# Dropping the zeros products between TensorE's steps, with a new table of the four engines' orders

## The chip, the cores and the metric

The kernel runs on the 8 cores of one Trainium2 chip. Each core takes 2 of the 16 sequences and computes them whole; the cores exchange nothing. The metric is the device time of the slowest core, in microseconds.

## What is computed

Two pre-norm decoder layers, in float32, on `x` of 16 x 128 x 128. A layer adds three blocks to `x`, each on the layer-normalized `x`: a causal self-attention with 16 heads, a cross-attention on a context of 120 rows of 96, and a feed-forward block that chooses experts. In layer 0 these are an attention with a slope by distance, a cross-attention with heads of 8 and an MLP behind it, and 16 experts of which 2 are chosen, with a shared one. In layer 1: an attention whose values are scaled by a gate, a cross-attention with heads of 64, and 4 experts of which 1 is chosen, with a normalization of its own.

The experts of layer 0 work in hyperbolic space. A token's state passes through its two chosen experts and the shared one in turn, and after each it is divided by a length:

```python
        def _lresnet(x, y, w):
            z = x + w * y
            inner = -z[..., :1] ** 2 + jnp.sum(z[..., 1:] ** 2, -1, keepdims=True)
            return jnp.sqrt(C) * z / jnp.sqrt(jnp.clip(-inner, EPS))
```

## The kernel before

A core's two sequences are two slots, 0 and 1. Each slot has its own buffers in SBUF and four PSUM banks of its own; tile names in the rows below end in the slot's number where the program has one per slot. Each engine has a list of steps for a sequence (the dictionaries that the `steps` functions return), the same for both slots. A string of zeros and ones per engine, in `ORDER`, says from which slot the next step is taken: it weaves two fixed lists into one stream, and `walk` writes that stream out. Engines meet through semaphores, one per giving engine and slot. A step that needs a result waits for its count, and every later step of that engine, of the other slot too, stands behind it.

The places that the change and the prediction touch:

- `keep_warm` (L932 to L936) is a step of TensorE. It waits for what its caller names, then multiplies a tile of zeros, 128 x 512 in bfloat16, as often as `KEEP_WARM` says for the place and the slot. The result lands in a bank that is written anew later; nobody reads it. `e.warm0`, `e.warm1` and `e.warm2` wait for the first, second and third "inner" of their slot, `x4.warm` for "var4"; the waits don't depend on the counts. Before anything else TensorE does seven more such products (L905).
- The end of layer 0's experts, on VectorE: L791 to L798 (step 0), L758 to L808 (the second output and its products), L812 to L820 (step 1), L824 to L828 (step 2), L832 (the residual sum). L791, L816 and L824 give the three "inner"s, and GpSimd answers each with a power (L328). L753 makes the shared expert's output out of TensorE's L1121 to L1124.
- The third attention, of layer 1: the statistics (L601 to L607), GpSimd's power (L318), `x4.norm` (L614), TensorE's turning of the rows (L926), ScalarE's copy with gain and bias (L390), the projection `a2.proj` (L942 to L949, five products of two records each but the last), `k_by_head` on VectorE (L634), the causal masks (L967), the scores (L995), VectorE's maxima and differences (L646, L648, L649), the transposes (L1005) and the sums of values (L1023). Masks and scores wait for L634 of their slot.
- Layer 1's feed-forward: TensorE's router product (L1193), the spread of the chosen expert (L1203), the experts' products (L1215 with L1217) and the outputs (L1222, L1225).

Of the kernel before, what the change touches and what calls it, by code (L numbers as in the profile page):

```python
# [106 lines left out]
def nth(n, name, k=0):  # L107

    names = SIGNALS[GIVER[name]]
    at = [i for i, other in enumerate(names) if other == name][k]  # L110
    return n // SLOTS * len(names) + at + 1
# [1 line left out]

KEEP_WARM = {'start': (7, 8), 'x0.proj': (1, 0), 'step0': (3, 5), 'step1': (1, 5), 'step2': (1, 2), 'x4': (1, 3), 'x5': (0, 1), 'x6': (0, 0), 'f.flip': (0, 1), 'f.out': (1, 1)}


ORDER = {
    "pool": "010101001000010111110101011001",  # L120
    "act": "010011000000010111010110011011110000001011110110101001001101100101101010010011011001001100000101"
           "111110100100110011000101011011001010101111",
    "dve": "010101000011110000011110100011110100011010001110010101011001000101001011011101001011101000111100"
           "00000100101111111100000011111100001111",
    "pe": "001101000011110000001001110100101011010111011000001101101101010100110101010100111010001101010011"
           "0000100011101101110000100100111101011001101101010001010001110000110010110011011100111111",
}


# [17 lines left out]
def decoder(nc, x, ctx, wts, rows, c16, c32, out):  # L147
# [6 lines left out]
    with ExitStack() as stack:  # L154
# [746 lines left out]
        def _(pe):  # L901
            ident = k32("ident")
            pe.wait_ge(warm, 1)
            for _ in range(KEEP_WARM["start"][0]):
                pe.matmul(b[SLOTS - 1][BANKS - 1], zeros[:, 0:128], zeros[:, :], start=True, stop=True)  # L905
# [14 lines left out]
            def steps(n):  # L920
# [11 lines left out]
                def keep_warm(at, *after):  # L932
                    for name, k in after:
                        pe.wait_ge(ev[name][s], nth(n, name, k))
                    for _ in range(KEEP_WARM[at][n]):
                        pe.matmul(b[s][0], zeros[:, 0:128], zeros[:, :], start=True, stop=True)  # L936
# [486 lines left out]
```

## Time and profile before

| | us |
|---|---|
| median of 3 runs | 137.58 (137.49 to 138.53) |
| the profiled execution | 137.55 |
| its span on the slowest core, core 0 | 135.7 |
| spans of the eight cores | 133.3 to 135.7 |
| busy: TensorE, VectorE, ScalarE, GpSimd | 116.7, 94.9, 73.6, 24.7 |

The span is the time from a core's first to its last instruction; all stretches below are counted from its start. A busy TensorE is not TensorE at its best: its products overlap, and a record of a product is longer than the time by which it holds the next one. The clock of TensorE has two levels here, 1.2 and 2.4 GHz; the granted clock gives its mean over a stretch as a share of 2.4 GHz.

### The profile page before, as it was taken

The numbers are of one execution on the slowest core, as the hardware profiler recorded it, in microseconds if no ns is written. First come the engines' busy times: TensorE is split into PE (matmuls) and PEld (weight loads), VectorE is DVE, ScalarE is ACT, GpSimd is POOL, SyncE is SP. The second block draws the span as 40 slices with busy tenths as digits, with TensorE's granted clock in tenths as the row PEclk, the third lists the DMA queues.
The fourth block names the chain that finished last, engine by engine and source line by source line (L and its number), as shares of the span: only waits on it lengthen the run. The fifth ranks groups of instructions, "written<-read, shape, count | busy, mean of one in ns | idle before, by whom it ended". The sixth has DMA issues, their size and how long they took to land.

```text
span 135.7 us, 2834 instructions; the slowest of 8 cores (133.3 to 135.7 us)
## 1 busy us (share of the span) xinstructions
PE 116.7 (86%) x1059; PEld 88.1 (65%) x1063; DVE 94.9 (70%) x319; ACT 73.6 (54%) x232; POOL 24.7 (18%) x51
## 2 busy tenths in 40 slices
PE   6699799997998999998957879988898788999960
PEld 2283467764685689897843426565796686898950
DVE  3744997579934475999899999893569977354421
ACT  3130777537984699834090308484499999423110
POOL 3307300110001100013635354101100001021101
PEclk9999999999999999999999999999999999999996
DMA  3999999920000000000000000000000000000000
GB/s 92 222 269 288 367 280 304 304 57 2 0 0 5 0 0 0 0 5 0 0 2 0 0 5 0 0 0 5 0 0 2 0 5 0 0 7 0 19 0 19
DMA packets 2701, 7.67 MB, mean 57 GB/s; under 512 B 432, under 2 KB 1696, under 8 KB 2336
## 3 DMA queue, kind: packets, MB, share of 16 engines
q1 hardware_dynamic: 2688, 7.50, 18.8%
q8 instruction: 8, 0.13, 0.4%
q14 instruction: 5, 0.04, 0.1%
HBM read 7.03 MB, written 0.13 MB: 53 GB/s over the span
## 4 chain that ended last, share of the span: by engine, by line
PE 36%; DVE 31%; ACT 17%; issue 8%; POOL 2%; DMA 2%; POOLq 0%; DVEq 0%
ACT big L448 6%; DVE big L649 5%; DVE top L648 4%; PE banks L1005 3%; DVE big L723 3%; PE banks L995 3%; PE banks L1145 3%; PE banks L1186 3%; PE banks L1023 3%; PE banks L1179 2%; DMA first<-x_dram 2%; PE banks L1215 2%; ACT big L420 2%; PE banks L1150 2%; PE banks L967 2%
## 5 line engine op out<-in xcount | busy, mean ns | idle before, releaser
L318 POOL TENSOR_TENSOR rstd<-variance,powers 128x1 f32<-128x1 f32 x14 | 7.8, 555 | 77.1 <-DVE variance L609 75.6
L420 ACT ACTIVATE big<-banks 128x512 f32<-128x512 f32 (+1 forms) x24 | 13.5, 599 | 2.9 <-PE banks L1005 2.6
L1005 PE MATMUL banks<-first,big 128*128 128x128 f32 (+1 forms) x96 | 13.8, 279 | 1.1 <-ACT big L413 0.7
L648 DVE TENSOR_REDUCE top<-banks 128x4 f32<-128x512 f32 (+1 forms) x18 | 12.1, 672 | 2.7 <-PE banks L995 2.7
L1005 PEld LDWEIGHTS banks<-first,big 128*128 128x128 f32 (+1 forms) x96 | 10.5, 140 | 5.2 <-ACT big L413 2.0
L649 DVE TENSOR_TENSOR big<-banks,top 128x512 f32<-128x512 f32 (+1 forms) x18 | 12.2, 680 | 0.6
L448 ACT ACTIVATE big<-banks,top 128x120 f32<-128x120 f32 x32 | 11.5, 469 | 0.0
L448 ACT ACTIVATION_READ_ACCUMULATOR big<-banks,top 128x1 f32 x32 | 9.6, 317 | 0.0
L413 ACT ACTIVATE big<-banks,top 128x128 f32<-128x128 f32 (+1 forms) x24 | 6.8, 370 | 4.3 <-DVE top L646 4.3
L1093 PEld LDWEIGHTS banks<-xT,weights 128*128 128x128 f32 x64 | 8.4, 192 | 0.6 <-issue 0.3
L1215 PE MATMUL banks<-big,weights 128*128 128x128 f32 x64 | 8.4, 280 | 0.2 <-DVE big L869 0.2
L1093 PE MATMUL banks<-xT,weights 128*128 128x128 f32 x64 | 8.4, 275 | 0.0
L1023 PE MATMUL banks<-big,v_ones 128*32 128x128 f32 (+1 forms) x192 | 7.7, 279 | 0.7 <-ACT big L420 0.5
L1215 PEld LDWEIGHTS banks<-big,weights 128*128 128x128 f32 x64 | 7.8, 192 | 0.5 <-DVE big L869 0.4
L322 POOL TENSOR_TENSOR small<-small,powers 128x3 f32<-128x3 f32 (+2 forms) x6 | 4.6, 778 | 18.7 <-DVE small L748 13.4
L1135 PE MATMUL banks<-weights,big 128*128 128x128 f32 x64 | 7.9, 278 | 0.0
L1135 PEld LDWEIGHTS banks<-weights,big 128*128 128x128 f32 x64 | 7.5, 192 | 0.2
L936 PE MATMUL banks<-zeros 128*128 128x512 bf16 x20 | 5.7, 393 | 2.0 <-DVE small L824 0.8
L995 PE MATMUL banks<-k_by_head,q_heads 32*128 32x512 f32 (+1 forms) x48 | 6.5, 613 | 0.5 <-ACT q_heads L400 0.5
L1023 PEld LDWEIGHTS banks<-big,v_ones 128*32 128x32 f32 (+1 forms) x192 | 4.5, 109 | 3.1 <-ACT big L420 2.2
L539 ACT ACTIVATE big<-banks 128x128 f32<-128x128 f32 (+1 forms) x6 | 1.9, 312 | 8.3 <-PE banks L1217 8.3
L614 DVE TENSOR_SCALAR xn<-res,mean_var,rstd 128x128 f32<-128x128 f32 x10 | 3.5, 345 | 3.7 <-POOL rstd L318 3.7
(224 smaller groups left out, 275.5 us busy)
## 6 DMA issues: line engine op xcount, KB each, us to landing
weights<-weights_dram SPq DMA_DIRECT2D x1, 1801.0 KB, 13.9
weights<-weights_dram SPq DMA_DIRECT2D x1, 1410.0 KB, 20.8
weights<-weights_dram SPq DMA_DIRECT2D x2, 512.0 KB, 15.6
weights<-weights_dram SPq DMA_DIRECT2D x1, 768.0 KB, 10.5
weights<-weights_dram SPq DMA_DIRECT2D x1, 449.5 KB, 6.5
row_parts<-dense_part_ SPq DMA_DIRECT2D x3, 112.2 KB, 15.3
weights<-weights_dram SPq DMA_DIRECT2D x1, 259.0 KB, 14.3
weights<-weights_dram SPq DMA_DIRECT2D x1, 256.0 KB, 3.6
```

The costliest lines, as they stand in the source:

```text
L318: pool.tensor_tensor(rstd[s][:, :], var[s][:, :], minus_half, ALU.pow).then_inc(ev[f"rstd{k}"][s], 1)
L413: ins = act.activation(shifted[s][:, keys * h:keys * h + keys], b[s][g][:, at:at + keys], ACT.Identity, bias=top[s][:, h:h + 1])
L420: act.activation(probs[s][0:keys, 4 * T * g:4 * T * g + 4 * T], b[s][g][0:keys, :], ACT.Exp, scale=scale)\
L448: ins = act.activation(probs[s][:, C * h:C * h + C], b[s][g][:, at:at + C], ACT.Exp, bias=top[s][:, h:h + 1], accum_out=rsum[s][:, h:h + 1])
L648: link(dve.tensor_reduce(largest, sc, AX.X, ALU.max))
L649: dve.tensor_tensor(shifted[s][:, 4 * keys * g:4 * keys * g + 4 * keys].rearrange("p (j t) -> p j t", j=4), sc, largest.unsqueeze(2).to_br ...
L995: pe.matmul(b[s][g][:, 0:4 * keys], qq[s][rows_, :], kx[s][rows_, 0:4 * keys], start=(a == 1), stop=True).then_inc(ev[f"scores{a}"][s], 1)
L1005: last = pe.transpose(b[s][g][0:keys, T * j:T * j + T], shifted[s][:, at:at + keys], ident)
L1023: last = pe.matmul(b[s][2 * half][VW * j:VW * j + VW, 0:T], vv[s][0:keys, VW * h - VW // 2 * r:VW * h - VW // 2 * r + VW], probs[s][0:keys ...
L1093: last = pe.matmul(b[s][k][:, 128 * c:128 * c + 128], w(2, name)[:, at:at + 128], xT[s][:, :], start=False, stop=(c == 3))
L1135: last = pe.matmul(to, kept[s][:, 1024 * j + 128 * c:1024 * j + 128 * c + 128], w(2, "w2")[:, 128 * c:128 * c + 128], start=False, stop=(c ...
L1215: pe.matmul(to, w(5, "w1")[:, FI * e + 128 * c:FI * e + 128 * c + 128], fT[s][:, T * e:T * e + T], start=(e == 0), stop=False)
```

## The change

All counts of `KEEP_WARM` but two become 0; `start` and `x0.proj` stay. (`f.out` is asked for by no step.) `keep_warm` itself stays as it is, with its waits. And all four strings of `ORDER` are new.

```diff
-KEEP_WARM = {'start': (7, 8), 'x0.proj': (1, 0), 'step0': (3, 5), 'step1': (1, 5), 'step2': (1, 2), 'x4': (1, 3), 'x5': (0, 1), 'x6': (0, 0), 'f.flip': (0, 1), 'f.out': (1, 1)}
+KEEP_WARM = {'start': (7, 8), 'x0.proj': (1, 0), 'step0': (0, 0), 'step1': (0, 0), 'step2': (0, 0), 'x4': (0, 0), 'x5': (0, 0), 'x6': (0, 0), 'f.flip': (0, 0), 'f.out': (0, 0)}
...
 ORDER = {
-    "pool": "010101001000010111110101011001",
...
+    "pool": "010101001000011011110101001101",
...
```

What the strings move, at the two places that matter below. TensorE, before, from the end of slot 1's second outputs (L1135) to slot 0's masks (`banks0` is slot 0's PSUM, `weights3` the third attention's weights):

```order
L1135 MATMUL banks1<-weights2,big1 128x128 x3
L936 MATMUL banks1<-zeros 128x512 [waits dve_done1]
L936 MATMUL banks1<-zeros 128x512 x4
L936 MATMUL banks0<-zeros 128x512 [waits dve_done0]
L926 MATMUL banks0<-first,xn0 128x128 [waits dve_done0]
L942 MATMUL banks0<-xT0,weights3 128x128 [waits act_done0,w_loaded3]
L943 MATMUL banks0<-xT0,weights3 128x128
L948 MATMUL banks0<-weights3,xT0 128x130
L949 MATMUL banks0<-row_parts,const16 128x130
L967 MATMUL banks0<-const16 128x512 x2
L936 MATMUL banks1<-zeros 128x512 [waits dve_done1]
L936 MATMUL banks1<-zeros 128x512 x4
```

And the same place of the changed kernel:

```order
L1135 MATMUL banks1<-weights2,big1 128x128 x3
L926 MATMUL banks0<-first,xn0 128x128 [waits dve_done0,dve_done1]
L942 MATMUL banks0<-xT0,weights3 128x128 [waits act_done0,w_loaded3,dve_done1]
L943 MATMUL banks0<-xT0,weights3 128x128
L948 MATMUL banks0<-weights3,xT0 128x130
L949 MATMUL banks0<-row_parts,const16 128x130
L967 MATMUL banks0<-const16 128x512 [waits dve_done1]
L967 MATMUL banks0<-const16 128x512
```

The zeros are gone. Their waits for slot 1's VectorE (`dve_done1`) stand now at slot 0's own instructions: that for the first "inner" at L926, that for the second, which stood behind the projection, at its first product L942, and that for the third at the first mask. In the same way the shared expert's output of slot 1 (L1121) now stands behind `e.warm1` of slot 0 and its wait, instead of ahead of it.

VectorE, a piece of the difference, from slot 1's residual sum to slot 0's first softmax pair. (`res1` and `xn1` are slot 1's, `k_by_head0` and `top0` slot 0's. In the kernel before, L634 of `k_by_head0` stands some rows higher, between L820 and L824 of slot 1.)

```order
 L832 SCALAR_TENSOR_TENSOR res1<-z1,small1,res1 128x128 [waits pool_done1,dve_order1]
-L601 BN_STATS stats0_1<-res1 128x6 [waits dve_order1]
+L634 SCALAR_TENSOR_TENSOR k_by_head0<-banks0,weights3,first 128x512 [waits pe_done0,w_loaded3,dve_order1]
+L601 BN_STATS stats0_1<-res1 128x6
 L592 MEMSET pad1 128x1 [waits dve_order1]
 L603 BN_AGGR mean_var0_1<-stats0_1 128x2
 L607 TENSOR_SCALAR variance1<-mean_var0_1 128x1 [waits dve_order1]
-L648 TENSOR_REDUCE top0<-banks0 128x4 [waits pe_done0]
-L649 TENSOR_TENSOR big0<-banks0,top0 128x512 [waits dve_order0]
 L614 TENSOR_SCALAR xn1<-res1,mean_var0_1,rstd1 128x128 [waits pool_done1]
+L648 TENSOR_REDUCE top0<-banks0 128x4 [waits pe_done0]
+L649 TENSOR_TENSOR big0<-banks0,top0 128x512 [waits dve_order0]
```

Slot 0's `k_by_head` moves behind steps 2 and the residual sum of slot 1, and slot 0's first maximum and difference move behind slot 1's normalization.

Elsewhere: in the first attention slot 1's second and third block of four transposes (L1005) go ahead of slot 0's turning back (L1031) on TensorE; in the second, slot 1's first block goes ahead of slot 0's sums of values (L1023); at the end slot 1's router product (L1193) goes ahead of slot 0's first output products (L1222, L1225), and on ScalarE its copy (L383) ahead of slot 0's first gelu. ScalarE's table load of slot 0 (L530) moves behind slot 1's squares (L493). The rest exchanges neighbours.

## Rows read from the trace of the kernel before

**Rows 1.** Windows: length, busy PE, PEld, DVE, ACT, POOL; granted clock, DMA.
```profile
62.00:82.00 20.00, 15.70 (x103) 10.19 (x103) 18.18 (x85) 6.40 (x24) 9.41 (x17) 1.00 0.00 1
```
**Rows 2.** The page's costliest groups: count, busy us, mean ns, idle before.
```profile
L936 PE MATMUL banks<-zeros 128*128 128x512 bf16 x20 | 5.7, 393 | 2.0 <-DVE small L824 0.8
```
**Rows 3.** Timeline of PE, 55 to 90 us: start, duration, instruction, idle before.
```profile
70.04 2.00 PE L1135 MATMUL banks<-weights,big 128*128 128x128 f32 x16
...
72.37 1.47 PE L936 MATMUL banks<-zeros 128*128 128x512 bf16 x6 [0.33 <-DVE small L791]
74.01 0.33 PE L926 MATMUL banks<-first,xn 128*128 128x128 f32 x1 [0.17 <-DVE xn L614]
75.04 0.46 PE L942 MATMUL banks<-xT,weights 128*128 128x128 f32 x2 [0.70 <-ACT xT L390]
```
**Rows 4.** Timeline of DVE, 56 to 100 us.
```profile
68.28 0.22 DVE L816 TENSOR_SCALAR small<-small 128x1 f32<-128x1 f32 x1
...
73.87 0.28 DVE L758 TENSOR_TENSOR big<-banks,extra 128x128 f32<-128x128 f32 x1
...
75.82 0.21 DVE L816 TENSOR_SCALAR small<-small 128x1 f32<-128x1 f32 x1
...
76.76 0.75 DVE L634 SCALAR_TENSOR_TENSOR k_by_head<-banks,weights,first 128x512 f32<-128x512 f32 x1
77.42 0.20 DVE L824 TENSOR_SCALAR small<-small 128x1 f32<-128x1 f32 x1
...
78.40 0.35 DVE L832 SCALAR_TENSOR_TENSOR res<-z,small,res 128x128 f32<-128x128 f32 x1
...
79.40 0.68 DVE L648 TENSOR_REDUCE top<-banks 128x4 f32<-128x512 f32 x1
...
80.73 0.34 DVE L614 TENSOR_SCALAR xn<-res,mean_var,rstd 128x128 f32<-128x128 f32 x1
...
83.04 0.75 DVE L634 SCALAR_TENSOR_TENSOR k_by_head<-banks,weights,first 128x512 f32<-128x512 f32 x1
...
85.56 0.69 DVE L648 TENSOR_REDUCE top<-banks 128x4 f32<-128x512 f32 x1 [0.45 <-PE banks L995]
```
**Rows 5.** Timeline of POOL, 56 to 100 us.
```profile
77.71 0.59 POOL L328 TENSOR_TENSOR small<-small,powers 128x1 f32<-128x1 f32 x1 [1.05 <-DVE small L824]
79.56 0.55 POOL L318 TENSOR_TENSOR rstd<-variance,powers 128x1 f32<-128x1 f32 x1 [1.27 <-DVE variance L607]
```
**Rows 6.** Timeline of PE, 55 to 90 us, slot 1's projection and scores.
```profile
82.01 0.49 PE L942 MATMUL banks<-xT,weights 128*128 128x128 f32 x2
...
84.41 1.14 PE L995 MATMUL banks<-k_by_head,q_heads 32*128 32x512 f32 x8
```
**Rows 7.** Windows: core 7, PE alone (two rows), then core 0, all engines.
```profile
130.00:131.00 1.00, 0.11 (x1) 1.00 0.00 0
131.00:132.00 1.00, 0.00 (x0) 0.88 0.00 0
...
133.00:134.00 1.00, 0.00 (x0) 0.00 (x0) 0.35 (x1) 0.00 (x0) 0.00 (x0) 0.77 0.00 0
```
**Rows 8.** The chain of waits (two rows), then the timeline of PE, first turns.
```profile
8.52 0.43 PE banks L943 x2
...
82.49 0.22 PE banks L943 x2
...
11.10 1.03 PE L995 MATMUL banks<-k_by_head,q_heads 32*128 32x512 f32 x8
```
**Rows 9.** Timeline of PE: the first attention, then the end of the kernel.
```profile
21.93 0.32 PE L1036 MATMUL banks<-first,xn 128*128 128x128 f32 x1
...
122.96 0.28 PE L1193 MATMUL banks<-weights,centred_T 128*128 128x4 f32 x2
...
124.14 0.22 PE L1217 MATMUL banks<-masksT,row_parts 128*128 128x128 bf16 x1
...
124.41 0.40 PE L1203 MATMUL banks<-const,masks 128*128 128x128 bf16 x4
```

## What the change will do, predicted from these rows

> **What bounds the kernel now.** I read the windows of the stages first. In the stretch from 62 to 82 us, where the experts stage of both slots ends and the third attention begins, VectorE works 18.18 of 20 us and TensorE 15.70 [rows 1]. The chain of waits runs there through VectorE's many small instructions, GpSimd's powers and ScalarE; it comes to TensorE only when slot 1's normalized rows are turned, behind L614 at 80.73 [rows 4]. TensorE sets the end in other stages, above all after 116 us. The products that go away are the group at L936: 20 of its 24 are on record, 5.7 us of busy time [rows 2]. One of the 24 stays (in front of slot 0's first projection), so 23 go, 21 of them in the stretch above. The reader is to see that they lie in time in which TensorE has nothing else to do: the six at 72.37 end at 73.84, and the next real work (L926, 74.01) waits not for them but for VectorE's L614 [rows 3]. Taking them away gives the chain nothing.
>
> **What is removed, and what stays.** The counts fall to zero, but `keep_warm` still waits. A wait with no product behind it holds the next instruction of TensorE's queue, and the new table puts other instructions there. Before, slot 0's projection (L942) began at 75.04 [rows 3]. Now it stands behind a wait for slot 1's second "inner", which VectorE gives with L816, at 75.82 + 0.22 = 76.04 [rows 4]. Its five products take some 0.96 us at full clock, so now 76.1 to 77.05. Behind it are ScalarE's copies of q and v and VectorE's k_by_head.
>
> **VectorE's order at 76 us.** Before, k_by_head of slot 0 (L634) ran at 76.76, ahead of L824 of slot 1 at 77.42: it holds VectorE for 0.66 [rows 4]. Now L824 runs at 76.76. GpSimd's last power (L328) then begins at 77.05 instead of 77.71 and ends at 77.64, and L832 runs at 77.74 instead of 78.40 [rows 4, 5]. But k_by_head now comes behind L832, whose 0.35 and the hand-over put it at 78.12; it ends at 78.87. (The projection at 77.05 is in time.) Its 0.66 eats the 0.66 won, so slot 1's statistics come when they did, and GpSimd's rstd is ready at 79.56 + 0.55 = 80.11 as before [rows 5]. Slot 1 wins only this: L614 no longer stands behind slot 0's first softmax pair, which began at 79.40, and runs at 80.17 instead of 80.73.
>
> Slot 0 pays. From the end of k_by_head to VectorE's first L648 lie the masks (L967) and the scores (L995): for slot 1 now 83.04 + 0.75 = 83.79 to 85.56, or 1.77 us [rows 4]. For slot 0 that gives 78.87 + 1.77 = 80.64, against 79.40. From there to slot 1's k_by_head VectorE needed 83.04 - 79.40 = 3.64 with L614 between (0.25), so 3.39 without it: 84.03 instead of 83.04, **0.99 later**. Slot 1's projection doesn't hold that up: it follows slot 0's first four transposes, which wait for the first softmax pair (80.64 + 1.41 = 82.05), so it runs at 82.55 instead of 82.01 and ends at 83.5 [rows 6]. Behind k_by_head stand slot 1's scores and the four pairs of its softmax, and everything up to 98 us waits for these. I take **+1.0**; between 0 (if the gap of 0.45 before 85.56 and others take it up) and 1.24 (all that slot 0 loses).
>
> **The clock.** The 21 products leave gaps. TensorE's work in the new order, at full clock: the shared expert's output of slot 1 (L1121 and on), now behind slot 0's second "inner", from 68.28 + 0.22 = 68.5 on; the second outputs of slot 1, now ending at 72.04 [rows 3], at best 0.2 sooner; one transpose of 0.33 at 74.01; the projection from 76.1. In the 4.1 to 4.3 us before 76.1 it works 0.33. The granted clock of this stretch is 1.00 now [rows 1]. At the kernel's end the same trace shows an idle TensorE: on core 7 it works the first 0.11 of the window from 130, and the window from 131 has a clock of 0.88, so the fall to 0.5 (1.2 GHz) came at 131.76, 1.65 us later; on core 0 the window from 133 has 0.77, a fall at 133.54, 2.4 us after its last product [rows 7]. The other six lie between. So I expect the fall on every core by 76 us, on some before 72. The Trainium skill ("TensorE: Matmul & The Clock Gate", section "Why this matters for your kernels") warns of idle gaps between bursts of products in mid-kernel; its row there names only a gap longer than the longest whole one here (from the second outputs to the transpose at 74.01), so by that row the clock would stay and the sum be without the next term. The trace's end speaks against it.
>
> What it costs: a pair of projection records takes 0.43 at half clock (8.52 us, in the first turns) and 0.22 at full [rows 8]. The second outputs of slot 1 would take 4 us instead of 2, to about 73.8, and VectorE asks for them at 73.87 [rows 4]: hidden, just. The projection takes 1.9 from 76.1, to 78.0, and k_by_head comes at 78.12: hidden, just. Then nothing hides it: the two masks cost 0.43 more, and the 1.15 us from the scores' start to VectorE (84.41 to 85.56 [rows 4, 6]) cost between nothing more and as much again. I take two thirds, 0.77, since part of it is handing over. Together **+1.2**. From 76.1 on TensorE is busy almost without a break at half clock; in its first turns the clock was at half at 8.52 and back by 11.10, where eight records of the scores take 1.03, as at 84.41 [rows 6, 8]. So I expect it back by about 82 us. If it isn't, slot 1's transposes, projection, masks and scores (0.45 + 0.95 + 0.62 + 1.15) double too, less the 0.53 by which the projection was early: some 2.6 more at most, and I count 2. So the clock costs from 0 to 3.2.
>
> **The other moves.** In the first attention slot 1's second and third block of transposes go ahead of slot 0's turning back, so slot 0's L1036, at 21.93 now, comes some 0.2 later and its chain with it; in the second attention a block of four transposes goes ahead of slot 0's sums of values: 0.1. Together +0.3, between 0 and 0.9 (both blocks whole, at the 0.45 that four transposes hold TensorE). At the end slot 1's router product (122.96) goes ahead of a bias and four products, 0.54 earlier; but the eight of L1215 still stand ahead of L1203 and end at 124.2 (the L1217 behind them starts at 124.14), so of the 124.41 only 0.2 is won [rows 9]: **-0.2**, between 0 and -0.54. The moves on ScalarE exchange neighbours inside busy stretches, and take slot 0's table load to where ScalarE waits for L926 (74.01); I count them at nothing, and uncovered they are within the bounds above.
>
> **Sum.** The profiled execution took 137.55, of which its span is 135.7; the median of the runs is 137.58, so the base is the same. 137.55 + 0.3 + 1.0 + 1.2 - 0.2 = 139.85, which I give as **139.8**.
>
> **Rivals.**
> *The clock stays up.* The longest whole gap, 2.2 us, is no longer than the longest that the end shows before a fall, and the transpose at 74.01 breaks the idle time. Then 137.55 + 0.3 + 1.0 - 0.2 = 138.65. Against it: eight cores of eight fell within 2.4 us.
> *The clock stays down longer*, into slot 1's projection and scores: 141.8. For it: slot 1's projection waits behind slot 0's transposes, another idle piece at half clock.
> *Everything hides.* VectorE's lost microsecond is taken up before 98 us by its waits, and only small terms of both signs are left: 137.5. Against it: those waits are for the very chain that is late.
> *Faster.* Slot 1 ends the kernel, and the new order favours it: L614 0.56 earlier, the router product 0.54 earlier. If slot 0's delay does not reach slot 1, 137.55 - 1.1 = 136.45. It decides where VectorE begins slot 0's first softmax pair: by 79.65, and slot 1's k_by_head is where it was; I have 80.64.
>
> **How the numbers follow.** Forecast 0.50 (its own range 138.9 to 141.0), clock up 0.20, clock down longer 0.10, hidden 0.12, faster 0.08. A measurement of this kernel tells about 1% from no change, 136.2 to 138.95. Faster by more: 0.06. Slower: most of the forecast (0.46), the longer fall (0.10) and a little of the others: 0.58. Within: 0.36. The range 137.4 to 141.4 leaves out the faster case, half of the longer fall and the edge of the hidden one, under 0.2.
>
> **What would show it.** Right: in windows of 70 to 82 us of the changed kernel a granted clock of 0.5 on most cores; L943 of slot 0 at 0.43 a pair; slot 0's k_by_head behind L832; from slot 1's L816 to its k_by_head about 9.4 us at half clock, 8.2 at full (83.04 - 75.82 = 7.2 now). A clock of 1.00 throughout: the first rival. Slot 1's L816 itself later by more than 0.3: the second outputs were not hidden. Wrong altogether: from slot 1's L816 to slot 0's first L648 no more than the 3.6 us of now (75.82 to 79.40), for then neither large term exists.

## The result, and the profile after

The changed kernel takes 139.48 us (median; 139.39 to 151.87), the kernel before beside it 137.54: a ratio of 1.0122, interval 1.0076 to 1.0169. Measured again later (E9, below) it took 139.55 against 137.61, ratio 1.0143 (1.0116 to 1.0170). So it is **slower by 1.4%** by the medians, 1.94 us in both comparisons. The profiled execution took 139.56 us with a span of 137.7 on core 1, against 137.55 and 135.7. The ratios leave out executions in which one half of the chip runs over 1% behind the other, such as the one of 151.87 here; E4 below loses four of its seven by that, so both its ratio and the median over all seven are given.

The windows of the changed kernel, the columns as in [rows 1]: first the stretch of 20 us, then pieces of it on core 1 and on core 3.

```profile
62.00:82.00 20.00, 12.97 (x80) 8.79 (x78) 16.05 (x81) 6.17 (x22) 9.33 (x17) 0.84 0.00 0
...
74.00:76.00 2.00, 0.30 (x1) 0.14 (x1) 1.83 (x13) 0.46 (x1) 0.55 (x1) 0.87 0.00 0
76.00:78.00 2.00, 1.90 (x8) 1.64 (x9) 1.73 (x9) 0.60 (x4) 1.14 (x2) 0.50 0.00 0
...
80.00:82.00 2.00, 2.00 (x9) 0.50 (x9) 0.35 (x1) 0.00 (x0) 1.73 (x5) 0.50 0.00 0
82.00:84.00 2.00, 0.92 (x8) 0.62 (x6) 1.94 (x4) 0.46 (x1) 0.06 (x1) 0.92 0.00 0
...
72.00:74.00 2.00, 0.31 (x2) 0.12 (x2) 1.82 (x14) 0.48 (x2) 0.58 (x2) 0.57 0.00 0
...
78.00:80.00 2.00, 1.80 (x9) 0.41 (x9) 0.78 (x2) 0.16 (x1) 1.64 (x4) 0.73 0.00 0
```

The granted clock of the 20 us is 0.84; it was 1.00 [rows 1]. The mean of a window gives the moment: on core 1, 0.87 over 74 to 76 means half clock for the last 0.52 us, so a fall at 75.5; 0.92 over 82 to 84 means half clock for the first 0.3, so a return at 82.3. On core 3 the same reading gives 72.3 and 79.1. The other six lie between: all eight cores fell.

TensorE's timeline on core 1, answering to [rows 3, 6], with the end of the kernel for [rows 9]:

```profile
74.11 0.30 PE L926 MATMUL banks<-first,xn 128*128 128x128 f32 x1 [2.53 <-DVE xn L614]
76.10 0.79 PE L942 MATMUL banks<-xT,weights 128*128 128x128 f32 x2 [1.68 <-DVE big L817]
76.68 0.63 PE L943 MATMUL banks<-xT,weights 128*128 128x128 f32 x2
...
77.66 1.06 PE L967 MATMUL banks<-const 128*128 128x512 bf16 x2
78.96 1.03 PE L967 MATMUL banks<-const 128*128 128x512 bf16 x2 [0.24 <-DVE k_by_head L634]
79.92 2.09 PE L995 MATMUL banks<-k_by_head,q_heads 32*128 32x512 f32 x8
81.94 0.47 PE L926 MATMUL banks<-first,xn 128*128 128x128 f32 x1
...
125.38 0.27 PE L926 MATMUL banks<-first,xn 128*128 128x128 f32 x1
125.49 1.06 PE L1215 MATMUL banks<-big,weights 128*128 128x128 f32 x8
126.44 0.39 PE L1203 MATMUL banks<-const,masks 128*128 128x128 bf16 x4
```

The zeros' six products before 74.01 are gone, and 2.53 us of idle time stand there. The projection (L942) waits for slot 1's second "inner", which L816 gives (the view names L817, which comes right behind it). The scores of slot 0 take 2.09 instead of 1.14. Slot 1's transpose at 81.94 follows them without a gap; this matters below.

VectorE's timeline on core 1, answering to [rows 4], with the last L628 of the kernel:

```profile
75.83 0.21 DVE L816 TENSOR_SCALAR small<-small 128x1 f32<-128x1 f32 x1
...
77.76 0.35 DVE L832 SCALAR_TENSOR_TENSOR res<-z,small,res 128x128 f32<-128x128 f32 x1
78.15 0.75 DVE L634 SCALAR_TENSOR_TENSOR k_by_head<-banks,weights,first 128x512 f32<-128x512 f32 x1
...
80.17 0.35 DVE L614 TENSOR_SCALAR xn<-res,mean_var,rstd 128x128 f32<-128x128 f32 x1 [0.66 <-POOL rstd L318]
82.03 0.69 DVE L648 TENSOR_REDUCE top<-banks 128x4 f32<-128x512 f32 x1 [1.51 <-PE banks L995]
...
85.28 0.74 DVE L634 SCALAR_TENSOR_TENSOR k_by_head<-banks,weights,first 128x512 f32<-128x512 f32 x1
...
87.78 0.69 DVE L648 TENSOR_REDUCE top<-banks 128x4 f32<-128x512 f32 x1 [0.43 <-PE banks L995]
...
135.05 0.35 DVE L628 SCALAR_TENSOR_TENSOR xl<-xn,rstd,y_state 128x128 f32<-128x128 f32 x1 [0.54 <-POOL rstd L318]
```

Slot 1's L816 comes at 75.83, where it was at 75.82 [rows 4]: up to here nothing is lost. (Over the eight cores it comes from 73.39 to 75.83; before, from 73.36 to 75.82.) Slot 1's `k_by_head` comes at 85.28 instead of 83.04, **2.24 later**, and 2.22 are still there at the next L648 (87.78 against 85.56 [rows 4]). From the L816 to the last L628 it is 59.22 us; before it was 57.21, by the last L628 of that kernel on core 0:

```profile
133.03 0.35 DVE L628 SCALAR_TENSOR_TENSOR xl<-xn,rstd,y_state 128x128 f32<-128x128 f32 x1 [0.54 <-POOL rstd L318]
```

The 2.01 between them is the difference of the spans. All the lost time is between 76 and 85 us.

The sum of the prediction holds two causes in this stretch, VectorE's order and the clock. Both changed at once, so the trace alone can't part them.

### The profile page after: what moved, and what is told of

It reads as the page before. It is cut to its first block, busy times and chain, and to the rows that moved or that the text cites. A ratio compares the mean times of both kernels' runs of the same rounds, so it can differ in the third digit from the quotient of the medians.

```text
span 137.7 us, 2797 instructions; the slowest of 8 cores (135.3 to 137.7 us)
## 1 busy us (share of the span) xinstructions
PE 114.8 (83%) x1040; PEld 87.1 (63%) x1040; DVE 95.0 (69%) x319; ACT 74.0 (54%) x232; POOL 24.7 (18%) x51
## 4 chain that ended last, share of the span: by engine, by line
PE 37%; DVE 30%; ACT 18%; issue 8%; DMA 2%; POOL 2%; POOLq 0%; DVEq 0%
ACT big L448 6%; PE banks L995 4%; DVE big L649 4%; DVE top L648 4%; DVE big L723 4%; PE banks L1005 3%; PE banks L1145 3%; PE banks L1186 3%; PE banks L1215 3%; PE banks L1179 2%; PE banks L967 2%; DMA first<-x_dram 2%; PE banks L1023 2%; ACT big L420 2%; PE banks L1150 2%
## 5 line engine op out<-in xcount | busy, mean ns | idle before, releaser
L1005 PE MATMUL banks<-first,big 128*128 128x128 f32 (+1 forms) x96 | 13.9, 280 | 2.7 <-DVE big L649 2.0
L1005 PEld LDWEIGHTS banks<-first,big 128*128 128x128 f32 (+1 forms) x96 | 10.4, 140 | 7.4 <-DVE big L649 3.9
L648 DVE TENSOR_REDUCE top<-banks 128x4 f32<-128x512 f32 (+1 forms) x18 | 12.1, 672 | 4.1 <-PE banks L995 4.1
L649 DVE TENSOR_TENSOR big<-banks,top 128x512 f32<-128x512 f32 (+1 forms) x18 | 12.2, 680 | 0.6
L1215 PE MATMUL banks<-big,weights 128*128 128x128 f32 x64 | 8.4, 280 | 0.2 <-DVE big L869 0.2
L1215 PEld LDWEIGHTS banks<-big,weights 128*128 128x128 f32 x64 | 7.8, 192 | 0.4 <-DVE big L869 0.3
L1135 PE MATMUL banks<-weights,big 128*128 128x128 f32 x64 | 7.9, 278 | 0.0
L995 PE MATMUL banks<-k_by_head,q_heads 32*128 32x512 f32 (+1 forms) x48 | 7.5, 696 | 0.5 <-ACT q_heads L400 0.5
L1023 PE MATMUL banks<-big,v_ones 128*32 128x128 f32 (+1 forms) x192 | 7.5, 278 | 0.4 <-ACT big L420 0.3
L1135 PEld LDWEIGHTS banks<-weights,big 128*128 128x128 f32 x64 | 7.5, 192 | 0.0
L926 PE MATMUL banks<-first,xn 128*128 128x128 f32 x12 | 4.0, 331 | 3.9 <-DVE xn L614 3.8
L926 PEld LDWEIGHTS banks<-first,xn 128*128 128x128 f32 x12 | 1.9, 158 | 7.6 <-DVE xn L614 3.9
L967 PE MATMUL banks<-const 128*128 128x512 bf16 x16 | 6.2, 488 | 0.4 <-DVE k_by_head L634 0.4
L614 DVE TENSOR_SCALAR xn<-res,mean_var,rstd 128x128 f32<-128x128 f32 x10 | 3.4, 345 | 4.4 <-POOL rstd L318 4.3
```

Of the source, the lines that this page charges most:

```text
L648: link(dve.tensor_reduce(largest, sc, AX.X, ALU.max))
L649: dve.tensor_tensor(shifted[s][:, 4 * keys * g:4 * keys * g + 4 * keys].rearrange("p (j t) -> p j t", j=4), sc, largest.unsqueeze(2).to_br ...
L967: pe.matmul(b[s][g].rearrange("p (j t) -> p j t", j=4), k16("ident"), k16("causal").unsqueeze(1).to_broadcast([128, 4, T]), start=True, st ...
L995: pe.matmul(b[s][g][:, 0:4 * keys], qq[s][rows_, :], kx[s][rows_, 0:4 * keys], start=(a == 1), stop=True).then_inc(ev[f"scores{a}"][s], 1)
L1005: last = pe.transpose(b[s][g][0:keys, T * j:T * j + T], shifted[s][:, at:at + keys], ident)
L1023: last = pe.matmul(b[s][2 * half][VW * j:VW * j + VW, 0:T], vv[s][0:keys, VW * h - VW // 2 * r:VW * h - VW // 2 * r + VW], probs[s][0:keys ...
```

## Experiments

**E1, the products alone.** The order of before with the counts of the change:

```diff
-'step0': (3, 5), 'step1': (1, 5), 'step2': (1, 2), 'x4': (1, 3), 'x5': (0, 1), 'f.flip': (0, 1)
+'step0': (0, 0), 'step1': (0, 0), 'step2': (0, 0), 'x4': (0, 0), 'x5': (0, 0), 'f.flip': (0, 0)
```

> The order of before, with the 23 products gone; the waits of keep_warm stay, at the places of before. No output depends on a zeros product. Theory (two sums: the order at 76 us +1.0, the clock +1.2, the end -0.2): only the clock is left, 137.55 + 1.2 = 138.8 us (138.3 to 139.3), the granted clock at 0.5 somewhere between 72 and 82 us on every core, slot 0's first L648 later than 79.40 by 1 us or more. Rival 'all of it is the clock': as the changed kernel, 139.5. Rival 'all of it is the order': 137.5, with the clock at 0.5 or not.

140.18 us (139.34 to 140.94; before 137.43), ratio 1.0175 (1.0147 to 1.0202): +2.75, more than the whole change. No theory had that. Windows of core 0, then of core 2, and below them TensorE's timeline on core 0:

```profile
82.00:86.00 4.00, 3.69 (x16) 3.09 (x17) 2.95 (x6) 2.58 (x9) 0.56 (x2) 0.50 0.02 4
86.00:90.00 4.00, 4.00 (x27) 2.17 (x29) 2.17 (x4) 1.07 (x2) 1.09 (x3) 0.75 0.00 0
...
78.00:82.00 4.00, 2.16 (x13) 0.84 (x13) 3.64 (x12) 0.12 (x1) 2.46 (x6) 0.93 0.00 0
82.00:86.00 4.00, 4.00 (x23) 2.92 (x21) 3.04 (x5) 2.86 (x10) 1.51 (x5) 0.61 0.00 0
```
```profile
78.38 2.09 PE L995 MATMUL banks<-k_by_head,q_heads 32*128 32x512 f32 x8
82.31 0.45 PE L926 MATMUL banks<-first,xn 128*128 128x128 f32 x1 [1.83 <-DVE xn L614]
...
86.57 1.06 PE L967 MATMUL banks<-const 128*128 128x512 bf16 x2
```

On core 0 the clock stays at half until 88 (0.75 over 86 to 90). On core 2 it is back for most of 78 to 82 and then falls a second time, to 85.1 (0.61 over 82 to 86: half clock for 3.1 of the 4 us). On both, slot 1's projection and masks run at half clock too, on core 2 those of the last pair not. What stands before this is an idle piece of 1.83 us behind slot 0's scores: in the order of before, slot 1's L614 runs on VectorE only behind slot 0's first softmax pair, and TensorE waits for it. In the changed kernel L614 is ahead of that pair, and TensorE has no such gap (81.94 above). All eight cores of E1 have that piece, 1.83 or 1.84 us long; on four of them (1, 5, 6 and 7) the clock was back by 81 and stayed. The slowest core sets the time, so the price of the clock depends on the order.

**E2, eight products back.** The changed kernel with

```diff
-'step0': (0, 0)
+'step0': (0, 8)
```

> The changed kernel with eight of the 23 products put back, all at one place: slot 1's step0, where TensorE waits for VectorE after the second outputs (72 to 74 us), so that none stands ahead of real work. Theory of two sums: the clock stays at 1.00 from 62 to 82 us, and only the order's cost is left: 137.55 + 1.0 - 0.2 = 138.35 us; slot 0's k_by_head stays at about 78.1, its first L648 at 80.6 (82.03 in the changed kernel). Rival 'all of it is the clock': 137.4. Rival 'all of it is the order': 139.5 with the clock at 1.00.

140.87 us (140.55 to 141.15), ratio 1.0244 (1.0221 to 1.0267): slower than with none. TensorE on core 5:

```profile
75.53 0.49 PE L942 MATMUL banks<-xT,weights 128*128 128x128 f32 x2 [1.63 <-DVE big L817]
...
78.38 1.03 PE L967 MATMUL banks<-const 128*128 128x512 bf16 x2 [1.30 <-DVE k_by_head L634]
79.34 2.09 PE L995 MATMUL banks<-k_by_head,q_heads 32*128 32x512 f32 x8
...
85.23 1.06 PE L967 MATMUL banks<-const 128*128 128x512 bf16 x2
```

The eight did keep the projection at full clock on this core (0.49 instead of 0.79). But the gaps of 1.63 and 1.30 are still there, and on seven of eight cores the clock fell in the second of them, between 75.9 and 77.6 us, later than without the eight, and was back only at 86.1 to 87.8. Slot 0's scores meet it all the same (2.09), and now slot 1's masks do as well (1.06 at 85.23; 0.59 in the changed kernel). The run says nothing on the order's price, for which it was meant.

**E3, the empty waits gone.** The changed kernel with

```diff
 def keep_warm(at, *after):
+    if not KEEP_WARM[at][n]:
+        return
```

> The changed kernel, where a keep_warm without products waits for nothing either, so that slot 0's projection (L942) no longer stands behind slot 1's second inner (L816, 75.8 us). Theory: the projection starts some 1 us earlier (about 75.1), still at half clock, but k_by_head of slot 0 stands behind L832 on VectorE at 78.1 all the same, so the time stays: 139.4 us (139.1 to 139.7). Rival 'the empty waits make the loss': L634 and the first L648 a microsecond earlier, 138.4.

140.78 us (140.42 to 141.60), ratio 1.0243 (1.0216 to 1.0271): 1.3 slower than the changed kernel, a miss. TensorE and VectorE on core 0 (the lines from L934 on stand two further down):

```profile
73.60 0.47 PE L926 MATMUL banks<-first,xn 128*128 128x128 f32 x1 [4.87 <-DVE xn L614]
74.77 0.77 PE L944 MATMUL banks<-xT,weights 128*128 128x128 f32 x2 [0.70 <-ACT xT L390]
...
78.54 1.03 PE L969 MATMUL banks<-const 128*128 128x512 bf16 x2 [1.18 <-DVE k_by_head L634]
```
```profile
77.73 0.75 DVE L634 SCALAR_TENSOR_TENSOR k_by_head<-banks,weights,first 128x512 f32<-128x512 f32 x1
...
85.63 0.75 DVE L634 SCALAR_TENSOR_TENSOR k_by_head<-banks,weights,first 128x512 f32<-128x512 f32 x1 [0.68 <-PE banks L951]
```

The step that was expected is there: on this core L816 is at 75.41, the projection begins 0.64 ahead of it (0.27 behind it in the changed kernel), and slot 0's `k_by_head` comes 2.32 behind it, as in the changed kernel (78.15 - 75.83). The empty waits delay nothing that counts. But they also spread TensorE's work: without them slot 1's second outputs go at 66.7 instead of 69.6, and the idle piece grows from 2.53 to 4.87 us. And since the projection comes earlier but `k_by_head` doesn't, TensorE now stands idle for 1.18 ahead of the last pair of masks, where it was 0.24 in the changed kernel. On six cores the clock then stays at half until 86 to 88, and slot 1's `k_by_head` waits 0.68 for a projection at half clock. Which of the two longer gaps keeps the clock down is not shown.

**E4, the place at 76 us undone, no products.** The changed kernel's steps in VectorE's string (slot, then step):

```diff
 1:e.step1
+0:a2.kx
 1:e.step2
 1:e.end
-0:a2.kx
 1:x4.stats
+0:a2.shift0
 1:x4.norm
-0:a2.shift0
```

and in TensorE's string:

```diff
 0:e.warm0
-0:e.warm1
 1:e.sides
+0:e.warm1
 0:e.warm2
 1:e.outB
-0:x4.warm
 1:e.warm0
+0:x4.warm
 0:x4.flip
-1:e.warm1
 0:a2.proj
-1:e.warm2
 0:a2.bias
+1:e.warm1
 0:a2.mask3
 0:a2.mask2
 0:a2.scores
+1:e.warm2
 1:x4.warm
```

> The changed kernel (no products) with the order of before at one place only: VectorE's k_by_head and shift of slot 0 between slot 1's last steps, and TensorE's stretch from slot 0's first keep_warm of the experts to slot 1's x4.warm; all other moves stay. Theory of two sums: the order's +1.0 goes, the clock's +1.2 and the end's -0.2 stay: 138.5 us. Rival 'all of it is the clock': 139.5. Rival 'all of it is the order at this place': 137.4. Against the kernel with the order of before throughout it should be 0.2 faster (the end).

Runs from 137.82 to 140.89, median 140.06; the ratio, of three of the seven (137.82, 138.71, 138.94), is 1.0074 (1.0044 to 1.0105). The three lie about the theory's 138.5, the other four above the rival's 139.5: within such a scatter no theory is chosen. Its profile shows the same idle piece as E1 (1.84 behind slot 0's scores) and half clock until 85.7 to 87.3 on five cores.

**E5, the order alone.** The changed order with all 23 products; the five of slot 1's step1 ahead of the wait instead of behind it:

```diff
 def keep_warm(at, *after):
+    if (at, n) == ("step1", 1):
+        for _ in range(KEEP_WARM[at][n]):
+            pe.matmul(b[s][0], zeros[:, 0:128], zeros[:, :], start=True, stop=True)
+        for name, k in after:
+            pe.wait_ge(ev[name][s], nth(n, name, k))
+        return
```

> The changed kernel's order with all 23 products back, in the counts of before; one keep_warm (slot 1's step1, five products) does them ahead of its wait instead of behind it, so that none stands in front of slot 0's projection when that is ready. With eight products back the clock still fell, at 75 to 77 us, between the transpose and the masks; here the gaps before and behind that are filled too. Theory of two sums: the clock stays at 1.00 from 62 to 90 us, k_by_head of slot 0 at about 78.1, its first L648 at 80.6, slot 1's k_by_head at 84.0, and the time is 137.45 + 1.0 - 0.2 = 138.25 us. Rival 'the order costs nothing once the clock is held': 137.3. Rival 'the order is the whole loss': 139.4 and more.

138.29 us (137.69 to 138.47; before 137.43), ratio 1.0050 (1.0027 to 1.0072); 0.86 between the medians. The clock is 1.00 from 63 to 93 us on every core. VectorE on core 6:

```profile
75.69 0.21 DVE L816 TENSOR_SCALAR small<-small 128x1 f32<-128x1 f32 x1
...
78.01 0.75 DVE L634 SCALAR_TENSOR_TENSOR k_by_head<-banks,weights,first 128x512 f32<-128x512 f32 x1
...
80.52 0.69 DVE L648 TENSOR_REDUCE top<-banks 128x4 f32<-128x512 f32 x1
...
83.77 0.74 DVE L634 SCALAR_TENSOR_TENSOR k_by_head<-banks,weights,first 128x512 f32<-128x512 f32 x1
```

and TensorE there, slot 0's last masks and its scores (the lines from L933 on stand six further down):

```profile
78.82 0.61 PE L973 MATMUL banks<-const 128*128 128x512 bf16 x2 [0.87 <-DVE k_by_head L634]
79.36 1.14 PE L1001 MATMUL banks<-k_by_head,q_heads 32*128 32x512 f32 x8
```

From L816 to slot 1's `k_by_head`: 8.08 us; before 7.22 (83.04 - 75.82 [rows 4]), in the changed kernel 9.45. So on the slowest core the order costs **0.86** and the fallen clock **1.37**. (Over the eight cores: 8.07 to 8.08, before 7.21 to 7.23, in the changed kernel 9.15 to 9.45, the least where the clock came back first.)

**E6, all other moves.** E4, which has the order of before at the one place, with all products:

```diff
-'step0': (0, 0), 'step1': (0, 0), 'step2': (0, 0), 'x4': (0, 0), 'x5': (0, 0), 'f.flip': (0, 0)
+'step0': (3, 5), 'step1': (1, 5), 'step2': (1, 2), 'x4': (1, 3), 'x5': (0, 1), 'f.flip': (0, 1)
```

> All products and their counts as before, the order of before at the one place at 76 us (VectorE's k_by_head and shift, TensorE's stretch from slot 0's first keep_warm of the experts on), and all other moves of the change. It prices those: by the terms of the sum +0.3 - 0.2, 137.45 + 0.1 = 137.55 us; by the trace of the changed kernel, where nothing was late before 76 us and the last stage was 0.2 earlier, 137.25 us.

137.42 us (137.21 to 138.31; before 137.43), ratio 0.9996 (0.9974 to 1.0018): no change. TensorE at the end, on core 2:

```profile
123.20 0.27 PE L926 MATMUL banks<-first,xn 128*128 128x128 f32 x1
123.53 1.05 PE L1215 MATMUL banks<-big,weights 128*128 128x128 f32 x8
```

Here L1215 begins 0.33 behind L926; in the changed kernel 0.11 (125.38 and 125.49). The new order has put slot 1's `f.warm` ahead of these products of slot 0, and with its count of 1 a zeros product stands there.

**E10, E6 without that one product:**

```diff
-'f.flip': (0, 1)
+'f.flip': (0, 0)
```

> The kernel with all products and all moves but those at 76 us (137.42 us), less one product: slot 1's at f.flip. In that kernel the eight products of L1215 ahead of L1203 start 0.27 us later behind L926 than in the changed kernel, and last stage's gain of 0.2 is not seen. Theory: that one product stood in their way, and without it L1215 follows L926 at once, L1203 comes 0.2 earlier, and the time is 137.2 us. Rival (the end's moves bring nothing): 137.4, as with it.

137.24 us (136.65 to 138.11; before 137.58), ratio 0.9967 (0.9940 to 0.9994): faster than the kernel before, if little. TensorE on core 5:

```profile
123.93 0.27 PE L926 MATMUL banks<-first,xn 128*128 128x128 f32 x1
124.04 1.06 PE L1215 MATMUL banks<-big,weights 128*128 128x128 f32 x8
```

The 0.11 is back. From slot 1's `k_by_head` to the last L628 it is 49.77 us on this core, as in the changed kernel; in E6, on core 2, it is 50.04. So the end's gain is real, and one zeros product had eaten it. (It is the traces that show it: the intervals of the two times, from two chips, overlap.)

**E7, one slot's products.** The kernel before with

```diff
-'step0': (3, 5), 'step1': (1, 5), 'step2': (1, 2), 'x4': (1, 3), 'x5': (0, 1), 'f.flip': (0, 1)
+'step0': (0, 5), 'step1': (0, 5), 'step2': (0, 2), 'x4': (0, 3), 'x5': (0, 0), 'f.flip': (0, 0)
```

> The kernel before with 9 of the 24 products gone: slot 0's (3, 1, 1 and 1) in the experts stage and at x4, slot 1's at x5, f.flip and f.out, and slot 0's at f.out; slot 1's fifteen between 72 and 81 us stay, so this stretch is as filled as before. Theory (the products pay only where TensorE would stand idle for long, between 72 and 81 us): the clock stays at 1.00 there and the time is that of before, 137.4 us (137.2 to 137.7). Rival 'every product is needed': the clock falls on some core between 68 and 76 us and the time is 138.5 or more.

(It is eight products, not nine, since no step asks for `f.out`.) 137.89 us (136.93 to 139.21; before 137.43), ratio 1.0026 (0.9994 to 1.0058): not told apart from no change, and its runs scatter more. In its profile the clock fell on four cores, between 68.9 and 74.5 us, and was back by 78. So the theory's clock failed, and so did the rival's time. Slot 0's six products, which stand between 66.9 and 73.8 us, are part of what holds the clock: without them TensorE is idle for 2.57 us ahead of slot 1's second outputs (L1130, on core 3), where the longest piece was 0.81 before. Not all six stood in idle time: behind the first three the shared expert's L1121 began at 67.36, in E1 at 66.28 (both on core 0).

**E8, the second gap closed.** The order of before without products (E1), and three of them back behind slot 0's scores:

```diff
-'x4': (0, 0)
+'x4': (0, 3)
```

> The order of before without products, 140.18 us so far, with three products put back at one place: slot 1's x4.warm, behind slot 0's scores, where TensorE otherwise stands idle for 1.83 us (80.4 to 82.3 on core 0 of that run). Theory now (the idle piece behind slot 0's scores is what keeps the clock down to 87.9 us on some cores, or brings a second fall at 82 us on others; the changed order is cheaper without products because slot 1's transpose follows the scores at once): the clock still falls at 68 to 76 us on every core, but no core has a second fall behind 80 us and none is at half clock later than 84 us; time 138.7 us (138.3 to 139.2). Rival (the falls before 76 us make the whole price, the later gap none): 140.2 as without these three.

138.38 us (138.20 to 138.74; before 137.61), ratio 1.0067 (1.0048 to 1.0085), against 1.0175 for E1. TensorE on core 7, and its windows:

```profile
77.93 2.09 PE L995 MATMUL banks<-k_by_head,q_heads 32*128 32x512 f32 x8
79.96 1.02 PE L936 MATMUL banks<-zeros 128*128 128x512 bf16 x3
81.77 0.33 PE L926 MATMUL banks<-first,xn 128*128 128x128 f32 x1 [0.79 <-DVE xn L614]
```
```profile
78.00:82.00 4.00, 3.21 (x14) 0.93 (x14) 2.64 (x9) 0.00 (x0) 2.21 (x5) 0.70 0.00 0
82.00:86.00 4.00, 3.89 (x28) 2.22 (x26) 3.64 (x6) 3.01 (x10) 1.47 (x4) 1.00 0.02 4
```

The falls before 76 us are as in E1, on all eight cores. None stays down beyond 81 and none falls again. Three products of 1.02 us take 2 of E1's 2.75 us away (0.77 are left against the kernel before): in this order the extra price was the gap behind the scores.

**E9, the changed kernel again**, without an edit.

> The changed kernel once more, on one chip with the others and in more rounds, for its distance from the kernel with the same order and all products (138.29 us): that is the clock's share. By the term of the prediction +1.2: 139.5 us.

139.55 us (139.42 to 141.70; before 137.61), ratio 1.0143 (1.0116 to 1.0170). From E5's 138.29 it is 1.26, but the two ran on different chips; each against the kernel before on its own chip, it is 1.94 - 0.86 = 1.08. The trace gives the clock's 1.37, less the end's 0.22, which E5 with its zeros product at `f.flip` doesn't have, so 1.15: about 0.1 either way, which the times can't tell.

## Why the prediction came out as it did

The forecast was 139.8, 0.3 above the result; slower by over 1%, its likeliest outcome, is what came. That it came so near is in part luck: the order was put too high by 0.14 and the clock too low by 0.17, and what is left is about the term of +0.3 that was wrong. By its terms:

- **VectorE's order at 76 us, +1.0: measured +0.86 (E5).** `k_by_head` of slot 0 was forecast at 78.12 and came at 78.15, slot 1's L614 at 80.17 and 80.17. At full clock slot 0's first L648 was to come 4.82 behind L816 (80.64 - 75.82) and came 4.83 behind it. From there to slot 1's `k_by_head` 3.39 were forecast and 3.25 measured: besides L614's 0.25, the step from the last L649 to `k_by_head` took 0.60 instead of 0.74. Before, slot 1's projection ended just there (at 83.00, `k_by_head` at 83.04), so it had a small part in the 3.64 that the prediction took for VectorE's alone.
- **The clock, +1.2: measured +1.37.** It fell on all eight cores before 76 us and was back by 82.3, as forecast; it fell first at 72.3, so slot 1's second outputs were not touched, which had been expected on some cores. They ended 0.46 sooner (71.58 against 72.04), where 0.2 was the most expected, so the gap behind them was 2.53 and not 2.2. The sign of 0.43 a pair at L943 holds from start to start (76.68 to 77.11); the record itself reads 0.63. The half clock at 8.52 was read from such a distance alone: the granted clock in that window of the kernel before reads 1.00, which no run explains. The projection at half clock ended in time for `k_by_head`, which has no wait before it at 78.15: hidden, just. The size came from the two unhidden pieces. The masks behind `k_by_head` take 1.03 a pair, in E5 0.61. From the scores' start to VectorE it was 82.03 - 79.92 = 2.11, where it had been 1.15 [rows 4, 6]: 0.96 more. The prediction took two thirds, 0.77; it was five sixths, so the part that is handing over is smaller than thought.
- **The end, -0.2: measured -0.22.** From slot 1's `k_by_head` to the last L628 it is 49.77 us, before 49.99. E10 shows it without the other two terms.
- **The other moves, +0.3: nothing.** This is the step that failed. L816, which lies behind both attentions, stands at 75.83 against 75.82: neither the turning back in the first attention nor the sums of values in the second reached a chain that ends last. E6, with all these moves and no loss, says the same. The term was made of blocks that a step is moved past (0.2 and 0.1), without a row that shows VectorE or ScalarE waiting for what comes later. A move past 0.45 us of work costs that only where the chain that ends last passes through it, and the prediction shows no row for that.

Sum as forecast +2.3; as measured 0.86 + 1.37 - 0.22 = 2.01, the difference of the spans.

Of the rivals, **everything hides** fell with the first term. **Faster** failed where it was said to be decided: slot 0's first L648 came at 82.03, and even at full clock 4.83 behind L816, not the 3.83 that it allowed. **The clock stays up** is the state of E5, 138.29 instead of 138.65: its sum held the same +0.3 (and the end's -0.2, which E5 doesn't have). The Trainium skill ("TensorE: Matmul & The Clock Gate", section "Why this matters for your kernels") warns of idle gaps in mid-kernel that are longer than the 2.53 us that stand here before the transpose. The trace disagrees with it as a bound: the clock fell on all eight cores, and a single transpose of 0.30 us between idle pieces of 2.53 and 1.68 did not hold it. In E2 it fell on seven cores, though behind 62 us the longest idle piece on core 5 was 1.73. **The clock stays down longer** did not come in this kernel, but in E1, E2 and E3, at 140.2 to 140.9.

What the prediction did not see is that its two large terms depend on each other. It added them; E1 shows that the clock alone, in the order of before, costs 2.75. The move that puts L614 of slot 1 ahead of slot 0's softmax was booked as a gain of 0.56 that nothing used. With the products gone it does more: it closes the gap behind slot 0's scores, and in the changed kernel the clock is back before slot 1's work. E8 shows that this gap is what counts in the order of before. It isn't the only one that can: E2 and E3 have no idle time behind slot 0's scores either, and on six or seven cores the clock stays down to 86 to 88 us, there with pieces of 1.30 and 1.18 ahead of the last masks. By E1 and the changed kernel, the new order costs 0.86 with the products and saves 0.8 without them (140.18 - 137.43 = 2.75 against 1.94), 0.2 of it at the end and the rest here.

## What to carry to other kernels

Work that nobody reads can hold TensorE's clock, and its price when dropped is read not from where it stands (here mostly in idle time) but from the work behind it: which products on the path that sets the end run before the clock is back, here at 1.7 to 1.8 times their time (masks 0.61 to 1.03, scores to VectorE 1.16 to 2.11). Such fillers and the order of the real work are one choice. A gap that the order leaves behind the first half-clock work can more than triple the loss (2.75 in E1, 0.77 in E8), eight of 23 fillers can be worse than none (E2), and taking a useless wait away can cost time, as it moves work from one gap to another (E3). A term for "moved past so much work" needs a row that shows who waits for the step moved; without one it is a bound and not an estimate.

## What was not expected of the hardware

- The granted clock fell in stretches in which TensorE was not idle as a whole: on core 1, 0.30 us of work stood between idle pieces of 2.53 and 1.68 us. In E2, on core 5, it fell with idle pieces of 1.63 and 1.30 us around a projection and a pair of masks at full clock.
- Cores that run the same program fell at different points of it and stayed down for different times: in E1, core 2 had the full clock back by 79 and lost it again to 85.1, while core 0 stayed at half to 88. The metric is the slowest core, so the worst of the eight counts.
- What stood ahead of the rise: in the changed kernel TensorE worked 1.90, 1.76 and 2.00 of each 2 us from 76 to 82, and the full clock was back at 82.3. In E1, core 0 had 1.83 us of idle time in that place (behind 5.62 us of work in the 5.81 before it, which had not brought the clock back) and waited to 88; in E8, with three products in it, every core had the full clock by 81.
